# A four-layer graph network: where TensorE does its part of adj*x within each step of the scan

### Which function is being tuned?

```python
x = _layernorm(x + _L0_gnn_ref(x, adj, ...))    # normalised neighbours
x = _layernorm(x + _L1_gnn_ref(x, adj, ...))    # softmax-weighted neighbours
x = _layernorm(x + _L2_gnn_ref(x, adj, ...))    # weights from distances
x = _layernorm(x + _L3_gnn_ref(x, adj, ...))
...
# _L3_gnn_ref: x is (4096, 128), adj is (4096, 4096)
h = relu(adj @ x @ gcn_w + gcn_b)
h = layernorm(h) * ln_g + ln_b
xz = h @ w_in                                   # 128 -> 256 (xc) and 256 (z)
u = silu(causal_conv4(xc) + conv_b)
dbc = u @ w_xp                                  # 256 -> 8 + 16 + 16
dt = softplus(dbc[:, :8] @ w_dt + b_dt)
# for each of 16 states, along 4096 rows:  hst = exp(dt * A) * hst + dt * B * u
y = sum_over_states(hst * C) + u * D_skip
return (y * silu(z)) @ w_out
```

### Which lines change?

In each step TensorE did its share of adj*x first, then the sums, then the preparation, in 15 of 16 steps with 6 or 7 matmuls each. Now the sums and the preparation come first and adj*x last, in the eight steps 0, 1, 2, 4, 6, 7, 12 and 14, with 12 matmuls each. The number of matmuls is the same.

```diff
                     for t in range(TN):
                         c, n = t // S, t % S
-                        if c + 3 < NC and n < 15:
-                            pe_ax(pe, c + 3, n * 32 // 5, (n + 1) * 32 // 5)
                         for s in sums_at(t):
                             pe_sum(pe, s)
                         if n == 11 and c:
                             pe_out(pe, c - 1)
-                        for k, step in steps(PE_STEPS, t):
+                        found = steps(PE_STEPS, t)
+                        for k, step in found:
                             pe_prep(pe, k, step)
+                        if c + 3 < NC and n not in BUSY_TURNS:
+                            i = sum(j not in BUSY_TURNS for j in range(n))
+                            pe_ax(pe, c + 3, 96 * i // FREE_TURNS, 96 * (i + 1) // FREE_TURNS)
...
+        BUSY_TURNS = (3, 5, 8, 9, 10, 11, 13, 15)
+        FREE_TURNS = S - len(BUSY_TURNS)
```

### What did one profiled run look like?

One profiled execution on the slowest core, in us unless ns is written; L12 is line 12 of the kernel. 1 busy time (PEld: TensorE's weight loads), 2 busy tenths in 40 slices (PEclk: granted clock), 3 DMA queues, 4 the chain that ended last, 5 costly groups with the idle time before them and its releaser, 6 DMA issues.

```text
span 1282.9 us, 16979 instructions
## 1 busy us (share of the span) xinstructions
PE 1069.8 (83%) x5955; PEld 593.9 (46%) x5955; DVE 896.9 (70%) x1771; ACT 560.1 (44%) x1068; POOL 552.3 (43%) x517
## 2 busy tenths in 40 slices
PE   5567666699999499999898998989899897969674
PEld 3466666466666255555343433434344343323231
DVE  4888888553434568787702688597886969898984
ACT  5788888410000210000015474565665656767541
POOL 0000000200000000101001799989797988999993
PEclk9755665599999799999999899999899998888887
DMA  9789989000000000000001243334343333343431
GB/s 306 275 292 321 321 313 334 29 1 1 1 1 1 2 1 1 1 1 1 17 1 43 91 138 110 132 108 139 100 131 103 127 128 122 135 132 133 148 130 37
DMA packets 64396, 141.37 MB, mean 110 GB/s; under 512 B 8744, under 2 KB 13616, under 8 KB 64304
## 3 DMA queue, kind: packets, MB, share of 16 engines
q1 hardware_dynamic: 64304, 140.22, 32.3%
HBM read 137.57 MB, written 2.62 MB: 109 GB/s over the span
## 4 chain that ended last, share of the span: by engine, by line
PE 22%; issue 9%; DVE 9%; POOL 8%; ACT 2%; DVEq 0%; POOLq 0%; ACTq 0%
PE bank L1427 9%; PE bank L589 6%; POOL z L1581 3%; PE bank L1397 3%; DVE bank L1628 2%; POOL z L1589 2%; POOL big L1581 1%; DVE z L1635 1%; DVE bn L1594 1%; POOL big L1589 1%; PE bank L1412 1%; DVE bank L1642 1%; PE bank L1391 1%; PE bank L1403 1%; DVE big L1635 1%
## 5 line engine op out<-in xcount | busy, mean ns | idle before, releaser
L1581 POOL TENSOR_TENSOR z<-big 128x512 f32<-128x512 f32 x184 | 228.7, 1269 | 17.1 <-PE bank L1427 16.6
L1427 PE MATMUL bank<-z,ident 128*128 128x512 f32 x368 | 194.3, 663 | 44.8 <-DVE z L1635 39.2
L589 PE MATMUL bank<-big,z 128*128 128x512 fp8e4 x768 | 184.1, 387 | 6.6 <-PEq L597 3.9
L611 PE MATMUL bank<-z,big 128*128 128x387 bf16 x1024 | 171.7, 330 | 17.0 <-DVE z L663 17.0
L1539 ACT ACTIVATE bank<-big,alog 128x512 f32<-128x512 f32 x256 | 166.3, 684 | 37.6 <-DVE big L1617 24.1
L484 PE MATMUL bank<-z,big 128*128 128x384 bf16 x1024 | 173.6, 328 | 3.3 <-DVE z L538 3.3
L348 PE MATMUL bank<-ident_bf,q_mem 128*128 128x128 bf16 x1024 | 118.5, 288 | 65.4 <-DVE q_mem L398 65.3
L367 ACT CAST big<-bank 128x1024 fp8e4<-128x1024 bf16 x128 | 126.6, 1023 | 50.2 <-PE bank L348 50.0
L1628 DVE TENSOR_TENSOR_SCAN bank<-bank,state,z 128x512 f32<-128x512 f32 x94 | 116.4, 1279 | 38.7 <-ACT bank L1539 16.7
L611 PEld LDWEIGHTS bank<-z,big 128*128 128x128 fp8e4 x1024 | 99.8, 98 | 88.8 <-DVE z L663 17.4
L1427 PEld LDWEIGHTS bank<-z,ident 128*128 128x128 f32 x368 | 74.8, 210 | 137.7 <-DVE z L1635 64.7
(11 more groups left out here) (176 smaller groups left out, 1333.8 us busy)
## 6 DMA issues: line engine op xcount, KB each, us to landing
z<-in_adj_dram SPq DMA_DIRECT2D x128, 512.0 KB, 5.9
big<-bc_rows SPq DMA_DIRECT2D x256, 256.0 KB, 3.5
out_dram<-q_mem SPq DMA_DIRECT2D x8, 256.0 KB, 2.4
z<-in_L_gnn_conv_w_dram SPq DMA_DIRECT2D x1, 512.0 KB, 3.6
bc_rows<-big SPq DMA_DIRECT2D x8, 64.0 KB, 2.4
win<-in_L_gnn_w_in_dram SPq DMA_DIRECT2D x1, 256.0 KB
wout<-in_L_gnn_w_out_dram SPq DMA_DIRECT2D x1, 128.0 KB
w0T<-in_L_gnn_W_dram SPq DMA_DIRECT2D x1, 64.0 KB, 1.8
```

Of the source, the lines that this page charges most:

```text
L589: last = nc.tensor.matmul(l3_bank(k)[:, :], z1[:, jb, part * D:(part + 1) * D], at8[:, 4 * k:4 * k + 4, jb, :], start=(i == 0), stop=(i == ...
L611: last = nc.tensor.matmul(bank[r % 8][:, 0:ZW - 1], at8[:, r, jb, :], z2[:, jb, 0:ZW - 1], start=(jb == 0), stop=(jb == T - 1))
L1427: nc.tensor.matmul(Y[h][:, :], ident[:, :], w_pairs[pair(t)][h], start=first_of_chunk(t), stop=last_of_chunk(t)).then_inc(m["summed"], 1)
L1581: nc.gpsimd.tensor_tensor(w_pairs[pair(t)][h], own(c)["dtu"][h], bs[t % BUFS], ALU.mult)\
```

### How long did it take before?

| what | before |
|---|---|
| time, median of 3 runs | 1282.32 us (1279.9 to 1286.98) |
| the profiled execution's own time / its span | 1284.67 us / 1282.9 us |
| TensorE busy (matmuls) | 1069.8 us, 83% of the span |
| VectorE busy | 896.9 us, 70% |
| ScalarE busy | 560.1 us, 44% |
| GpSimd busy | 552.3 us, 43% |
| mean granted TensorE clock | 0.885 of full speed |
| TensorE busy in 860 to 940 us / 1100 to 1180 us | 74.24 / 66.62 of 80 us |
| GpSimd busy in 860 to 940 us / 1100 to 1180 us | 70.99 / 79.48 of 80 us |

### Did it help?

About level: a run takes 0.37% more time than it did.

| what | after | before |
|---|---|---|
| time, median of 20 runs each | 1288.79 us (1283.78 to 1291.68) | 1283.79 us (1279.9 to 1287.54) |
| ratio to before, 95% interval | 1.0037 [1.0026, 1.0048] | |
| the profiled execution's own time / its span | 1288.56 us / 1286.9 us | |
| TensorE, VectorE busy | 1070.6, 897.3 us | |
| ScalarE, GpSimd busy | 559.7, 552.7 us | |

The change costs 0.37%, about 5 us. Each engine's busy time is within 1 us of before, so the loss is in waits.

What follows compares the result with a forecast made beforehand. It took TensorE alone to bound each adj*x chunk up to the last dt matmul, then ScalarE-VectorE round trips. Some +3 us over five chunks, less 1 to 2 us, gave +1 to +2 us: 1284 us, range 1269 to 1299 us.

Steps and rivals of the forecast that it cites:

- 60 for 58 matmuls between a chunk's first sum and the last dt matmul: TensorE's part of a chunk: two more adj*x matmuls there, at 1.51 us for seven, cost 0.43 us a chunk.
- dbc (the matmuls at L1403, ahead of dt) would end 3.3 us later without harm: Before the last dt: all 60 matmuls precede dbc, ending about 3.3 us later, but the following gap closes to nearly as before.
- The further 0.2 us for bunched decays: Between dbc and the last dt: ScalarE's decays bunch up, perhaps 0.2 us a chunk.
- this cost in five chunks, some +3 us: From first sum to last dt: +0.65 us a chunk, some +3 us for the five chunks carrying adj*x.
- adj*x behind the sums lets the gate start about 1 us earlier where TensorE came last: Chunk end: six matmuls (2.52 us) no longer stand between two sums; 1 to 2 us taken off in all.
- adj*x in the wait ahead of a chunk's first sum is free: Outside first sum to last dt: adj*x runs in TensorE's idle time and costs nothing.
- The strongest way to slower: Before a chunk's first sum: TensorE idles more, clock falls, 3 us in each of five chunks, 1298 us; slower by over 0.5%: 0.31.

### Why the prediction came out as it did

The main cause of the 0.37% is that the slow spell of TensorE's clock (a stretch at half clock around its wait at the end of a chunk) ends too late after the change, and then lies under the last two sums (L1427) of a chunk of 512 rows. Times are counted here from the last dt matmul (L1412), which ends the part of a chunk that TensorE bounds. In the kernel before, the spell was over after 24.8 to 27.2 us; after the change it is over only after 29.2 to 29.5 us at three of four chunk ends. The gate, with which VectorE closes the chunk (L1642, L1645), waits for these sums, and starts after 30.0 to 30.1 us at these three, where it is 29.0 us undisturbed. The twelve adj*x matmuls that step 0 now has behind the sums are pushed past the gate's end and hold up the next chunk's first sum, which starts 3.68 us behind the gate for 2.92, by 0.76 us. By the two traces the late gates are +1.9 us and the hold-up +2.5 us of a net +4.3. Moving just six matmuls from step 14 to step 12 took the gates back to 29.0 us and the first sums to 2.9 to 3.1 us behind them, with the spell over after 24.2 to 26.2 us, and the time from 1288.67 to 1284.79 us on the same chip, 0.9996 of before.

Why the spell ends so late is open. Step 14's twelve matmuls for seven make TensorE idle later, for 4.1 us instead of 5.0, and moving six of them away cures it. But with step 14 as changed and step 0's share split around the sums as before, the idle time was 4.1 us too and the spell was over after 24.4 to 27.5 us.

- That the kernel would stay within 0.5%, at 1284 us with 1269 to 1299 us as the range: it did, at 1288.79 us, but it is slower by more than its interval. The forecast was +1 to +2 us; measured were +5.0 us, and +3.1 us on a second chip. That no measurable change would come is therefore wrong.
- That 60 for 58 matmuls between a chunk's first sum and the last dt matmul cost 0.43 us a chunk: right. The traces show 41.20 for 40.78 us in three of four chunks, 1.2 us in all. That dbc (the matmuls at L1403, ahead of dt) would end 3.3 us later without harm was right too: ScalarE reads it 39.15 us after the gate instead of 35.26, 0.76 of it from the hold-up, and from there to the last dt it is 5.73 us instead of 8.44. The further 0.2 us for bunched decays did not show. The sum counted this cost in five chunks, some +3 us; the first of them, chunk 0, became faster instead (below).
- That adj*x behind the sums lets the gate start about 1 us earlier where TensorE came last, for which 1 to 2 us were taken off: this step failed in the change, with the sign. By itself it agrees with what was measured: with only step 0 changed in the kernel before, no gate was late (29.0 us at all four chunk ends, where one had been at 30.17), though one slow spell lasted to 27.0 us, as long as that behind the late gate before (27.2). What was wrong is that the clock at the chunk's end was taken as it had been. With all steps changed the sums themselves ran in the slow spell (3.78 and 2.31 us for 1.88 and 1.88), and the gate came later by 0.95 and 1.08 us at two chunk ends and hardly moved at two.
- That adj*x in the wait ahead of a chunk's first sum is free was put at nothing also for the twelve matmuls now behind the sums of step 0. It holds only if they end before the gate does; in an engine that works in order they otherwise hold up what comes next. With late sums they did not end in time, 0.76 us at three chunk ends. With only step 0 changed they were late at two chunk ends even with the gate on time, by 0.58 and 1.93 us.
- The strongest way to slower, a clock that falls before the TensorE part and makes it start at half speed, was half right: the clock did the harm, but on the last sums of the old chunk. The part behind the gate ran at 1.00, with the twelve matmuls of step 0 just before it. With them moved to step 12 or to step 14, that very case came: 43.0 us for 41.2, so 1.8 us a chunk and not the 3 us forecast, with medians of 1292.72 and 1289.26 us.
- Not foreseen: chunk 0 became 1.2 us faster. There GpSimd sets the end, and its wait for sums (L1581 for L1427, 700 to 786 us; total us, times, longest) is 1.2 us shorter, first before, then after:

```profile
POOL z L1581 <- PE bank L1427: 13.6, 6, 8.2
```

```profile
POOL z L1581 <- PE bank L1427: 12.4, 4, 10.3
```

This gain is not steady. Four more profiles with the same chunk 0 as the change show 79.3 us once and 79.6 us twice, but 81.8 us (with a wait of 14.9 us) in the fourth, where before it was 80.4. Each profile is one execution, so the pieces of a kernel are to be read with its median beside them.

### What carries over to other kernels?

Filler work in an engine's idle time is not free in two ways: it must end before the waiting instruction is released, and on TensorE, as here, moving it can move the stretch at half clock onto other instructions. Look up which short, urgent instructions sit right behind a long wait and read their granted clock by stretch; shifting six matmuls by two steps was worth about as much here (3.9 us) as the whole reordering cost. Taking all filler out of the wait just ahead of a part that TensorE alone bounds cost 1.8 us at that part's head.

### What did the runs show of the hardware that was not expected?

The clock fell at each of the chunk ends 1 to 3 in the profiles of the kernel before, of the change and of the kernel with six matmuls moved from step 14 to step 12, around idle times of 4.1 to 5.3 us. In the change it fell only after the work had begun again: the sum right behind the wait still took only 2.67 us, between 1.88 at full and 3.78 at half speed. The spells at half clock lasted from 3.4 to 7 us, and the longest did not always cost time: in the kernel before with only step 0 changed, one of about 7 us was over 27.0 us after the last dt, and the gate was on time (29.04 us). What counted was which instructions the spell covered. After a wait of 2.79 us, with two waits of about 1.5 us and full-clock work ahead of it (step 0's share moved to step 14), the first instructions ran at 0.62.
